# Filling the first two expert tiles from the first four batches, in an alignment and mixture-of-experts kernel

## The chip, the cores and the metric

The kernel runs on one core of a Trainium2 chip. The metric is the device time of one execution in microseconds (us); the time before is a median of three runs.

## The reference, cut to what matters

Eight batches of 100 tokens of width 256 are aligned to 361 context rows each by dynamic time warping. The aligned rows are added to the tokens; attention output and two norms follow, and then each of the 800 tokens goes to two of eight experts.

```python
x = x + align(ctx_1024, layernorm(x))      # per batch: distances, cost recursion, backtrack, scatter-add
# ffn of n = layernorm(x):
h = n + einsum('bsh,oh->bso', _layer_norm(n, ln1_g, ln1_b), attn_w)
t = _layer_norm(h, ln2_g, ln2_b).reshape(-1, H)          # 800 x 256
logits = einsum('th,eh->te', t, gate_w)                  # 800 x 8
top_vals, top_idx = top_k(logits, 2); rw = softmax(top_vals)
for e in range(8):                                       # gate_proj, up_proj: 1024 x 256; down_proj: 256 x 1024
    oe = einsum('ti,hi->th', silu(t @ gate_proj[e].T) * (t @ up_proj[e].T), down_proj[e])
    out = out + comb[:, e:e + 1] * oe                    # comb holds rw at the two chosen experts
x = x + (h + out)
```

## The kernel before

First stage: distances of all batches. Then the cost recursion and the backtrack run as 57 serial steps each on VectorE, from both ends of the path. The middle stage turns the path into a 0/1 matrix by batch pair (four pairs, `g`), multiplies it with the context on TensorE (`expand`), adds the tokens, normalises, does the attention product (`attend`), normalises again and finds each token's two experts (`logits`). After the last pair, ranks by expert are counted with products, the 1,600 choices get slots in tiles of 128, each tile belonging to one expert, and a table of tiles is made; the number of tiles that an expert gets is its count over 128, rounded up, at least one, and the loops skip tiles that are not used. Tile 0 holds expert 0's first 128 choices and is picked from SBUF by products with a 0/1 matrix; every later tile's rows come from memory by an indirect DMA, once the slot list is known. Per tile TensorE does two half tiles of gate and up products (`gate_up`) and two of down products (`down`); down weights sit in a ring of five, and the load of expert 5's waits for the last tile of expert 0, that of expert 6's for the last tile of expert 1, and so on.

Of the kernel before, what the change touches and what calls it, by code (L numbers as in the profile page):

```python
# [10 lines left out]
I32 = mybir.dt.int32  # L11
# [31 lines left out]
DEC_LAST = [(1, 3), (0, 1)]  # L43
# [3 lines left out]
IDLE = 17  # L47
# [3 lines left out]
NT = (TOP * NB * J + NE * (ST - 1)) // ST  # L51
# [6 lines left out]
def align_and_route(nc, x, ctx_t, ctx_n, ln, attn_t, gate_t, gate_proj, up_proj, down_proj, out):  # L58
    with ExitStack() as stack:
# [60 lines left out]
        exit_n = sb("exit_n", [128, W])  # L120
        first_n = sb("first_n", [128, W])
# [42 lines left out]
        table = sb("table", [1, 2, NT + 1], I32)  # L164
        ends_i = sb("ends_i", [1, NE], I32)
        elsewhere = sb("elsewhere", [128, NB])
        first_at = sb("first_at", [128, NB])
# [77 lines left out]
        first = shared[:, n * (ST + 6 * NT) // 2:n * (ST + 6 * NT) // 2 + NB * ST].rearrange("p (b s) -> p b s", b=NB)  # L245
# [118 lines left out]
        def _(sp):  # L364
            load_x(sp, 0)
            load_ctx(sp, 0)
            load_x(sp, 2)
# [30 lines left out]
            for q in range(2):  # L398
                load_gate_up(sp, slice(0, 1), 0, q)
# [25 lines left out]
        def _(pool):  # L425
# [75 lines left out]
            add_shift(1)  # L501
            add_shift(2)
            add_h(0)
            add_shift(3)
            add_h(1)
# [13 lines left out]
            for t in range(1, 4):  # L519
                fetch_rows(t)  # L520
# [28 lines left out]
        def _(act):  # L549
            act.wait_ge(s_pool, 2)  # L550
            nc.scalar.activation(std[:, 1, 0:1], eps[:, 0:1], ACT.Sqrt)
            act.wait_ge(s_pool, POOL_FIRST)
            load_x(act, 1)
# [33 lines left out]
            squares(1)  # L587
            copy_turned_x(2)
            distances(0, 2)
            squares(2)  # L590
            copy_turned_x(3)
            distances(2, 2)
            squares(3)
# [80 lines left out]
            nc.scalar.activation(spans_at[0:NB, :, :], bank[7][0:NB, 0:2 * J].rearrange("p (q j) -> p q j", q=2),  # L674
                                 ACT.Copy).then_inc(s_at, 1)
            act.wait_ge(s_pool, POOL_ALL)
            for g in range(PG):
                act.wait_ge(s_wide, g + 1)
                for c in range(CN):
                    last = nc.scalar.activation(off_centre[0:CROWS[c], g, c, :].rearrange("p (b j) -> p b j", b=2),  # L680
                                                bank[g][0:CROWS[c], 0:4 * J].rearrange("p (b q j) -> p b q j", b=2, q=2)[:, :, 0, :],
                                                ACT.Abs, bias=row_bias[0:CROWS[c], c:c + 1])
                last.then_inc(s_abs, 1)
# [13 lines left out]
            def second_norm(g):  # L697
                act.wait_ge(s_scale, g + 1)
                for b in (2 * g, 2 * g + 1):
                    last = nc.scalar.activation(xn[0:J, b, :], xs[0:J, b, :], ACT.Identity,  # L700
                                                scale=rstd[0:J, 0, b:b + 1], bias=shift[0:J, 0, b:b + 1])
                last.then_inc(s_y, 1)

            def h_deviation(g):
                act.wait_ge(s_hv, g + 1)
                nc.scalar.activation(std[0:J, 2, 2 * g:2 * g + 2], mv[0:J, 2, 2 * g:2 * g + 2, 1],
                                     ACT.Sqrt, bias=eps[0:J, 0:1]).then_inc(s_hdev, 1)

            def third_norm(g):
                act.wait_ge(s_hscale, g + 1)  # L710
# [4 lines left out]

            deviation(0)
            copy_turned(0)
            deviation(1)
            second_norm(0)
            second_norm(1)  # L720
            deviation(2)
            copy_turned(1)
            second_norm(2)
            h_deviation(0)
            deviation(3)
            copy_turned(2)
            copy_turned(3)
            second_norm(3)
            h_deviation(1)
            act.wait_ge(s_exp, PG)  # L730
            third_norm(0)
            third_norm(1)
            h_deviation(2)
            third_norm(2)
            h_deviation(3)
            third_norm(3)
            act.wait_ge(s_dif, 1)
            nc.scalar.activation(tops[0:J, :, :], tops[0:J, :, :], ACT.Sigmoid).then_inc(s_sig, 1)

            def silu(n, q):  # L740
# [3 lines left out]
                nc.scalar.activation(act_g[:, q, :], bank[q][:, :], ACT.Silu).then_inc(s_silu, 1)  # L744

# [17 lines left out]
            load_tile(1, 1)  # L763
            silu(0, 0)
            silu(1, 1)
            load_tile(2, 0)
            with act.Fori(0, (NT - 2) // 2) as i:
                tile(2 * i + 1, 1)
                tile(2 * i + 2, 0)
            with act.If(used > NT - 1):  # L770
                silu(2 * NT - 2, 0)
                silu(2 * NT - 1, 1)

        @block.vector
        def _(dve):
# [68 lines left out]
            square_out(1)  # L844
            square_out(2)
            square_out(3)
            add_halves(2)
            norms_by_row(4)
            square_out(4)
            square_out(5)  # L850
            add_halves(3)
# [16 lines left out]
            nc.vector.tensor_scalar(centre[:, :], way8, (4.0 * NP + 4.0) / KB / KB, -4.0 / KB, ALU.mult, ALU.add)  # L868
            nc.vector.memset(ends_at[:, :], 0.0)
            nc.vector.tensor_scalar(reach[:, :, 0:1], block_at.unsqueeze(1).to_broadcast([128, W + 1, 1]), float(KB - 1), None,  # L870
                                    ALU.is_lt)
            nc.vector.memset(least[:, 0:1], BIG)
            link(nc.vector.tensor_scalar(from_batch[:, :], lanes[:, :], batch16, None, ALU.subtract))
# [85 lines left out]
            for i in reversed(range(W)):  # L959
# [8 lines left out]
                if i == 0:  # L968
                    step(find_passed(*DEC_LAST[0]))
                dve.wait_ge(s_back, W - i)  # L970
                if i:
# [3 lines left out]
            step(find_diags(*DEC_LAST[0]))  # L975
            dve.wait_ge(s_enter, 2 * W + 1)
            link(find_passed(*DEC_LAST[1]))
            link(find_diags(*DEC_LAST[1]))
            count_late(0, 3)
# [3 lines left out]
            link(nc.vector.tensor_tensor(exit_n[:, :], reach_n[:, 0:W], diag_n[:, :], ALU.add))  # L983
# [5 lines left out]
            for g in range(PG):  # L989
                dve.wait_ge(s_abs, g + 1)  # L990
                for c in range(CN):
                    size = bank[g][0:CROWS[c], 0:4 * J].rearrange("p (b q j) -> p b q j", b=2, q=2)[:, :, 1, :]
                    last = nc.vector.tensor_tensor(stage[0:CROWS[c], c, 2 * g:2 * g + 2, :],
                                                   off_centre[0:CROWS[c], g, c, :].rearrange("p (b j) -> p b j", b=2), size,
                                                   ALU.is_le)
                last.then_inc(s_stage, 1)
# [56 lines left out]
            def logits(g):  # L1053
                both, o = (2 * g, 2 * g + 1), slice(2 * g, 2 * g + 2)
                dve.wait_ge(s_hv, g + 1)
                dve.wait_ge(s_read, g + 1)
                dve.wait_ge(s_hdev, g + 1)
# [39 lines left out]
            nc.vector.tensor_tensor(tops[0:J, :, 1], top[0:J, :, 1], top[0:J, :, 0], ALU.subtract).then_inc(s_dif, 1)  # L1097
            dve.wait_ge(s_pick, 1)
            link(nc.vector.tensor_scalar(elsewhere[0:J, :], chosen[0:J, :, 0], 1.0, -BIG, ALU.subtract, ALU.mult))
# [26 lines left out]
            ranks = bank[4][0:J, 0:NB * NE].rearrange("p (b e) -> p b e", b=NB)  # L1126
            dve.wait_ge(s_rank, 1)
            link(nc.vector.tensor_tensor(first_at[0:J, :], ranks[:, :, 0], elsewhere[0:J, :], ALU.add))
            for b in range(0, NB, 2):
                nc.vector.tensor_tensor(first[0:J, b:b + 2, :], first_at[0:J, b:b + 2].unsqueeze(2).to_broadcast([J, 2, ST]),  # L1130
                                        row_no[0:J, :].unsqueeze(1).to_broadcast([J, 2, ST]), ALU.is_equal).then_inc(s_first, 1)
            link(nc.vector.tensor_copy(count[:, :], bank[4][:, NB * NE:NB * NE + NE]))
# [5 lines left out]
            link(nc.vector.tensor_tensor(base[:, :], ends[:, :], tiles[:, :], ALU.subtract))  # L1138
# [459 lines left out]
```

## Time and profile before

| | |
|---|---|
| median of 3 runs | 351.78 us (350.61 to 353.94) |
| profiled execution, its own time | 350.58 us |
| its span | 348.8 us |
| mean granted TensorE clock | 0.918 of full speed |
| busy: PE, DVE, ACT, POOL | 280.4, 170.2, 99.5, 60.1 us |

The span is what the profiler saw between the first and the last instruction; all times in profile rows count from its start. PE is TensorE's products, PEld its weight loads, DVE VectorE, ACT ScalarE, POOL GpSimd. The next rows are from the profile page: the span in 40 equal slices of 8.72 us, busy share in tenths, and the granted clock of TensorE in tenths of full speed. The middle stage lies in slices 13 to 17 (counted from 0), the tiles behind it.

```profile
PE   7983668870003999889489999999999999999992
DVE  3944788879999688887512222122221222211220
PEclk9998599896555999999879999999999999999998
```

### The profile page before, as it was taken

The page shows a single profiled execution, that of the slowest core. Times are in us where ns is not written, and L with a number is a line of the kernel's source. Part 1 is how long each engine was busy: PE and PEld are TensorE (multiplying, and loading weights), DVE is VectorE, ACT ScalarE, POOL GpSimd, SP SyncE. Part 2 cuts the span into 40 slices and gives each one's busy share as a digit, 9 for nine tenths or more (in the row PEclk, how much of TensorE's full clock was granted, in tenths as well). Part 3 has the DMA queues.
Part 4 walks back from the last instruction along what each step waited for, and adds up shares of the span by engine and source line. Part 5 has one row for each costly group of instructions (what it writes and reads, how often), then busy time and mean ns, then how long its engine had stood idle before and what let it go on. Part 6 is the DMA issues. An engine that isn't in the chain of part 4 may idle for free. (4 is left out here: it accounts for less than half of the span.)

```text
span 348.8 us, 6596 instructions
## 1 busy us (share of the span) xinstructions
PE 280.4 (80%) x1932; PEld 247.9 (71%) x1933; DVE 170.2 (49%) x852; ACT 99.5 (29%) x383; POOL 60.1 (17%) x79
## 2 busy tenths in 40 slices
PE   7983668870003999889489999999999999999992
PEld 2762557870002777458379999999999999999991
DVE  3944788879999688887512222122221222211220
ACT  2483134335778546532001010110101101101010
POOL 1720000000000005410212221122211222201111
PEclk9998599896555999999879999999999999999998
DMA  7922989930000000027925699979778666786311
GB/s 186 248 68 69 136 309 333 425 148 0 2 0 3 1 0 2 1 85 224 340 69 161 177 313 302 331 208 297 219 255 263 175 196 199 254 249 181 102 15 17
DMA packets 36239, 57.26 MB, mean 164 GB/s; under 512 B 10021, under 2 KB 17541, under 8 KB 34833
## 3 DMA queue, kind: packets, MB, share of 16 engines
q10 hardware_dynamic: 19818, 32.33, 27.7%
q1 hardware_dynamic: 13376, 20.62, 18.6%
q0 software_dynamic: 3024, 4.07, 7.5%
q8 instruction: 8, 0.13, 0.2%
q14 instruction: 13, 0.11, 0.1%
HBM read 52.09 MB, written 4.91 MB: 163 GB/s over the span
## 5 line engine op out<-in xcount | busy, mean ns | idle before, releaser
L1509 PE MATMUL bank<-big,weights 128*128 128x128 f32 x1024 | 121.2, 277 | 1.5 <-DVE big L1107 1.5
L1509 PEld LDWEIGHTS bank<-big,weights 128*128 128x128 f32 x1024 | 119.4, 194 | 3.1 <-issue 1.4
L1116 DVE TENSOR_TENSOR big<-cost,bank 128x512 f32<-128x512 f32 x32 | 22.0, 687 | 111.1 <-PE bank L1509 67.8
L744 ACT ACTIVATE cost<-bank 128x512 f32<-128x512 f32 x32 | 19.1, 597 | 153.8 <-PE bank L1509 153.8
L1521 PE MATMUL bank<-weights,big 128*128 x256 | 61.0, 381 | 0.3 <-issue 0.2
L1521 PEld LDWEIGHTS bank<-weights,big 128*128 128x128 f32 x256 | 46.1, 190 | 5.9 <-issue 0.9
L1308 PE MATMUL bank<-attn_w,ident 128*128 128x256 f32 x38 | 11.1, 452 | 33.7 <-DVE reach L961 33.7
L513 POOL DMA_INDIRECT cost<-normed_rows,fetch x15 | 14.9, 993 | 118.2 <-PE bank L1496 100.7
L1308 PEld LDWEIGHTS bank<-attn_w,ident 128*128 128x128 f32 x38 | 8.5, 231 | 35.5 <-issue 34.0
L531 POOL DMA_INDIRECT out<-big,target x16 | 25.3, 1583 | 36.5 <-DVE big L1123 32.8
L492 POOL TENSOR_TENSOR xn<-xn,shift_row 100x512 f32<-100x512 f32 x4 | 5.0, 1269 | 116.2 <-ACT xn L700 116.2
L1367 PE MATMUL bank<-cost,ident 128*128 128x138 f32 x38 | 10.0, 350 | 13.1 <-DVE cost L903 13.1
L961 DVE TENSOR_TENSOR_SCAN reach<-stops,below,reach 128x47 f16<-128x47 f16 x57 | 18.0, 315 | 2.0
L903 DVE TENSOR_TENSOR_SCAN cost<-shared,cost,big 128x46 f32<-128x46 f32 x57 | 17.9, 314 | 2.0
L1123 DVE TENSOR_SCALAR big<-bank,slot_w 128x256 f32<-128x256 f32 x16 | 7.7, 484 | 20.7 <-PE bank L1521 20.7
L1242 PE MATMUL bank<-idle 128*128 128x512 bf16 x56 | 15.2, 421 | 3.1 <-DVE xn L1032 1.3
L1367 PEld LDWEIGHTS bank<-cost,ident 128*128 128x128 f32 x38 | 6.6, 215 | 14.7 <-issue 8.3
L657 ACT ACTIVATE big<-reach 128x46 f16<-128x46 f16 x55 | 13.0, 236 | 11.2 <-DVE reach L940 9.7
L651 ACT ACTIVATE shared<-bank 128x138 bf16<-128x138 f32 x19 | 5.5, 287 | 31.1 <-PE bank L1370 31.1
L1107 DVE TENSOR_SCALAR big<-bank,ln_w 128x128 f32<-128x128 f32 x32 | 11.5, 401 | 5.1 <-PE bank L1496 5.0
L1242 PEld LDWEIGHTS bank<-idle 128*128 128x128 bf16 x56 | 5.6, 107 | 10.3 <-issue 2.5
L1267 PE MATMUL bank<-shared,weights 128*114 128x300 f32 x32 | 11.3, 438 | 1.0 <-DMA shared<-ctx_t 1.0
(260 smaller groups left out, 384.1 us busy)
## 6 DMA issues: line engine op xcount, KB each, us to landing
weights<-gate_proj ACTq DMA_DIRECT2D x30, 512.0 KB, 6.0
weights<-up_proj ACTq DMA_DIRECT2D x30, 512.0 KB, 7.0
weights<-down_proj SPq DMA_DIRECT2D x8, 1024.0 KB, 16.0
shared<-ctx_t SPq DMA_DIRECT2D x8, 300.0 KB, 6.5
ctxn<-ctx_n SPq DMA_DIRECT2D x2, 1024.0 KB, 6.1
weights<-gate_proj SPq DMA_DIRECT2D x2, 512.0 KB, 12.0
weights<-up_proj SPq DMA_DIRECT2D x2, 512.0 KB, 13.1
distance_rows<-turned SPq DMA_DIRECT2D x6, 143.8 KB
```

The lines of the kernel that those rows point to most:

```text
L513: pool.indirect_dma_start(row_in[:, t % 2, :], None, normed[:, :], bass.IndirectOffsetOnAxis(ap=fetch[:, t:t + 1], axis=0)).then_inc(s_row ...
L531: pool.indirect_dma_start(out[:, :], bass.IndirectOffsetOnAxis(ap=target[:, t:t + 1], axis=0), scaled[:, t % 2, :], None, compute_op=ALU.a ...
L657: nc.scalar.activation(scrap[:, i, :], reach[:, i, 1:BR + 1], ACT.Copy, accum_out=reach_n[:, i:i + 1]).then_inc(s_reach, 1)
L744: nc.scalar.activation(act_g[:, q, :], bank[q][:, :], ACT.Silu).then_inc(s_silu, 1)
L903: nc.vector.tensor_tensor_scan(cost[:, s + 1, 1:BR + 1], best[:, s, :], big[:, s, :], cost[:, s + 1, 0:1], ALU.min, ALU.add).then_inc(s_ce ...
L961: nc.vector.tensor_tensor_scan(reach[:, i, 1:BR + 2], stops[:, i, :], reach[:, i + 1, 0:BR + 1], below[:, i:i + 1], ALU.max, ALU.min).then ...
L1116: nc.vector.tensor_tensor(hidT[:, q, :, :], act_g[:, q, :].rearrange("p (f j) -> p f j", f=4), bank[2 + q][:, :].rearrange("p (f j) -> p f ...
L1242: nc.tensor.matmul(bank[o][:, :], idle[:, 0:128], idle[:, :], start=True, stop=True)
L1308: nc.tensor.matmul(bank[o][:, 0:256], ident[:, :], attn_w[:, 0, :], start=True, stop=True)
L1367: nc.tensor.matmul(differ[:, 0, :, :], ident[:, :], cost[:, s:s + GC, 0:BR], start=True, stop=False)
L1509: last = nc.tensor.matmul(bank[2 * k + q][:, f * ST:(f + 1) * ST], gate_up_w[:, p, k, c, o:o + 128], tT[:, p, c, :], start=(c == 0), stop= ...
L1521: last = nc.tensor.matmul(bank[6][:, 0:H], hidT[:, q, f, :], down_w[:, bass.ds(at + o, H)], start=(q == 0 and f == 0), stop=(q == 1 and f ...
```

## The change

- Tiles 0 and 1 belong to experts 0 and 1 and hold up to 128 of their tokens of the first four batches (`AHEAD`, `EARLY`). Both are picked from SBUF by products behind the last `attend`; fetched rows begin with tile 2. What is left of experts 0 and 1 gets tiles of its own behind tile 1 (`left`, `ends`). The gate and up weights of both are loaded with the first group of weights.
- Ranks are counted twice: for the first four batches (`early_rank`), and later for all eight.
- The middle stage's order changes: the tokens are put into the accumulator by a product with the identity ahead of `expand` (`start_expanded`) and ScalarE copies the sum out, in place of VectorE's add; `expand` waits by part and not by pair; `logits` takes two pairs at once; products that only kept TensorE busy between `attend` and the tiles are gone, and those ahead of the middle are fewer.
- The last backtrack step (row 0) is left out and its value put in directly (`corner`).
- In the first stage the second load of tokens moves from ScalarE's queue to SyncE's, 15 instead of 17 idle products start the kernel, and some operations of ScalarE, VectorE and TensorE change places.

```diff
 PG = NB // 2
 LAG = [0, 1, 2, 3, 4]
 DEC = [(i, i + 3) for i in range(W - 3, 2, -3)]
-DEC_LAST = [(1, 3), (0, 1)]
+DEC_LAST = (1, 3)
 BIG = 1e30
 EPS = 1e-5
 RING = 5
-IDLE = 17
+IDLE = 15
 SOON = 12
 TOP = 2
 ST = 128
-NT = (TOP * NB * J + NE * (ST - 1)) // ST
+AHEAD = 2
+EARLY = NB // 2
+NT = (TOP * NB * J + AHEAD * ST + NE * (ST - 1)) // ST
 MT = -(-NB * J // ST)
 GW = 2 * HC * F
 DW = FC * H
...
-            for q in range(2):
-                load_gate_up(sp, slice(0, 1), 0, q)
+            for t in range(AHEAD):
+                for q in range(2):
+                    load_gate_up(sp, slice(t, t + 1), t, q)
...
-                if t >= 3:
+                if t >= AHEAD + 2:
...
-            for t in range(1, 4):
+            for t in range(AHEAD, 4):
...
-            load_x(act, 1)
...
+            def copy_expanded(g):
+                act.wait_ge(s_exp, g + 1)
+                nc.scalar.activation(xs[0:J, 2 * g:2 * g + 2, :], bank[4 + g][0:J, :].rearrange("p (b h) -> p b h", b=2),
+                                     ACT.Copy).then_inc(s_x2, 1)
...
+            def early_inputs(t, o):
+                act.wait_ge(s_in_t, t + 1)
+                for c in range(HC):
+                    last = nc.scalar.activation(tT[:, t, c, :], bank[o][:, c * ST:(c + 1) * ST], ACT.Identity,
+                                                scale=ln_w[:, 2, c:c + 1], bias=ln_w[:, 3, c:c + 1])
+                last.then_inc(s_in, 1)
...
+            early_inputs(0, 5)
+            h_deviation(2)
+            early_inputs(1, 1)
+            nc.scalar.activation(std[:, 1, 0:1], eps[:, 0:1], ACT.Silu)
+            third_norm(2)
+            silu(0, 0)
+            third_norm(3)
+            act.wait_ge(s_dif, 1)
+            nc.scalar.activation(tops[0:J, :, :], tops[0:J, :, :], ACT.Sigmoid).then_inc(s_sig, 1)
+            silu(1, 1)
...
-            for i in reversed(range(W)):
+            for i in reversed(range(1, W)):
...
-                dve.wait_ge(s_exp, g + 1)
-                nc.vector.tensor_tensor(two(xs, g), two(xs, g), pair(4 + g), ALU.add).then_inc(s_x2, 1)
...
             expanded(0)
+            scales(0)
             expanded(1)
-            scales(0)
             scales(1)
+            hidden_state(0)
+            hidden_state(1)
             expanded(2)
             scales(2)
-            hidden_state(0)
+            found = logits(0)
+
+            def choose(b, found):
+                o = slice(b, b + EARLY)
+                dve.wait_ge(s_v, found)
+                for k in range(TOP):
+                    last = nc.vector.tensor_tensor(picked[0:J, k, o, :], iota_e[0:J, :].unsqueeze(1).to_broadcast([J, EARLY, NE]),
+                                                   topi[0:J, o, k:k + 1].to_broadcast([J, EARLY, NE]), ALU.is_equal)
+                link(last)
+                nc.vector.tensor_tensor(chosen[0:J, o, :], picked[0:J, 0, o, :], picked[0:J, 1, o, :],
+                                        ALU.add).then_inc(s_pick, 1)
+
+            choose(0, found)
             expanded(3)
-            logits(0)
             scales(3)
-            hidden_state(1)
-            logits(1)
+
+            dve.wait_ge(s_pick, 1)
+            link(nc.vector.tensor_scalar(elsewhere[0:J, :, :], chosen[0:J, 0:EARLY, 0:AHEAD], 1.0, -BIG, ALU.subtract, ALU.mult))
+            early_ranks = bank[4][0:J, 0:EARLY * NE].rearrange("p (b e) -> p b e", b=EARLY)
+            dve.wait_ge(s_rank, 1)
+            nc.vector.tensor_scalar(early_low[0:J, :, :], early_ranks[:, :, 0:AHEAD], float(ST), None, ALU.is_lt)
+            nc.vector.tensor_scalar(not_filled[:, :], bank[4][:, EARLY * NE:EARLY * NE + AHEAD], -float(ST), 0.0, ALU.add, ALU.min)
+            link(nc.vector.tensor_tensor(first_at[0:J, :, :], early_ranks[:, :, 0:AHEAD], elsewhere[0:J, :, :], ALU.add))
+            for e in range(AHEAD):
+                nc.vector.tensor_tensor(first[0:J, e, :, :], first_at[0:J, :, e:e + 1].to_broadcast([J, EARLY, ST]),
+                                        row_no[0:J, :].unsqueeze(1).to_broadcast([J, EARLY, ST]), ALU.is_equal).then_inc(s_first, 1)
...
             hidden_state(2)
-            logits(2)
             hidden_state(3)
-            found = logits(3)
-            dve.wait_ge(s_v, found)
-            for k in range(TOP):
-                last = nc.vector.tensor_tensor(picked[0:J, k, :, :], iota_e[0:J, :].unsqueeze(1).to_broadcast([J, NB, NE]),
-                                               topi[0:J, :, k:k + 1].to_broadcast([J, NB, NE]), ALU.is_equal)
-            link(last)
-            nc.vector.tensor_tensor(chosen[0:J, :, :], picked[0:J, 0, :, :], picked[0:J, 1, :, :],
-                                    ALU.add).then_inc(s_pick, 1)
+            found = logits(2)
+            choose(EARLY, found)
...
+            hidden(0, 0)
+            at = EARLY * NE + NE
+            ranks = bank[4][0:J, at:at + NB * NE].rearrange("p (b e) -> p b e", b=NB)
+            counts = bank[4][:, at + NB * NE:at + NB * NE + NE]
+            dve.wait_ge(s_rank, 2)
+            nc.vector.tensor_tensor(count[:, 0:AHEAD], counts[:, 0:AHEAD], not_filled[:, :], ALU.subtract)
+            link(nc.vector.tensor_copy(count[:, AHEAD:NE], counts[:, AHEAD:NE]))
             link(nc.vector.tensor_tensor(more[:, :, :], count[:, :].unsqueeze(2).to_broadcast([128, NE, MT]),
                                          steps[:, :].unsqueeze(1).to_broadcast([128, NE, MT]), ALU.is_gt))
-            link(nc.vector.tensor_reduce(tiles[:, :], more[:, :, :], AX_X, ALU.add))
-            link(nc.vector.tensor_tensor_scan(ends[:, :], tiles[:, :], zero8[:, :], 0.0, ALU.add, ALU.add))
+            nc.vector.tensor_reduce(tiles[:, :], more[:, :, :], AX_X, ALU.add)
+            nc.vector.tensor_reduce(left[:, 0:AHEAD], more[:, 0:AHEAD, 1:MT], AX_X, ALU.add)
+            link(nc.vector.tensor_reduce(left[:, AHEAD:NE], more[:, AHEAD:NE, :], AX_X, ALU.add))
+            link(nc.vector.tensor_tensor_scan(ends[:, :], left[:, :], zero8[:, :], float(AHEAD), ALU.add, ALU.add))
...
+            hidden(1, 1)
...
+            hidden(2, 0)
...
+            def start_expanded(g):
+                nc.tensor.matmul(bank[4 + g][0:J, :].rearrange("p (b h) -> p b h", b=2), ident[0:J, 0:J],
+                                 xs[0:J, 2 * g:2 * g + 2, :], start=True, stop=False)
+
             pe.wait_ge(s_small, 48)
-            pe.wait_ge(s_back, W - 10)
-            keep_awake(14)
+            pe.wait_ge(s_fold, 4)
+            pe.wait_ge(s_back, W - 16)
+            for g in range(PG):
+                start_expanded(g)
+            pe.wait_ge(s_back, W - 5)
+            keep_awake(4)
+            pe.wait_ge(s_back, W - 2)
+            keep_awake(2)
+            pe.wait_ge(s_enter, 2 * W - 1)
+            keep_awake(2)
...
+            def rank(n, o):
+                at = o + n * NE
+                nc.tensor.matmul(bank[4][0:J, o:at], before[0:J, 0:J], chosen_f[:, 0:n * NE], start=True, stop=False)
+                for d in range(1, n):
+                    nc.tensor.matmul(bank[4][0:J, o + d * NE:at], ones[0:J, 0:J], chosen_f[:, 0:(n - d) * NE],
+                                     start=False, stop=(d == n - 1))
+                for b in range(n):
+                    last = nc.tensor.matmul(bank[4][:, at:at + NE], ones[0:J, :], chosen_f[:, b * NE:(b + 1) * NE],
+                                            start=(b == 0), stop=(b == n - 1))
+                last.then_inc(s_rank, 1)
+
+            def early_rank():
+                pe.wait_ge(s_pick, 1)
+                rank(EARLY, 0)
...
             expand(0)
-            expand(1)
+            expand(1, 0, 1)
             turn_expanded(0)
-            expand(2)
+            expand(1, 1)
             attend(0)
             turn_expanded(1)
-            expand(3)
+            expand(2, 0, 1)
             attend(1)
+            expand(2, 1)
+            expand(3, 0, 1)
             turn_expanded(2)
+            expand(3, 1)
+            attend(2)
+            early_rank()
             turn_expanded(3)
-            attend(2)
             attend(3)
-            stay_awake(18, 1)
-            pe.wait_ge(s_h, PG)
-            stay_awake(7, 1)
-            pe.wait_ge(s_hscale, PG)
-            stay_awake(6, 1)
-
-            pe.wait_ge(s_pick, 1)
-            chosen_f = chosen[0:J, :, :].rearrange("p b e -> p (b e)")
-            nc.tensor.matmul(bank[4][0:J, 0:NB * NE], before[0:J, 0:J], chosen_f, start=True, stop=False)
-            for d in range(1, NB):
-                nc.tensor.matmul(bank[4][0:J, d * NE:NB * NE], ones[0:J, 0:J], chosen_f[:, 0:(NB - d) * NE],
-                                 start=False, stop=(d == NB - 1))
-            for b in range(NB):
-                last = nc.tensor.matmul(bank[4][:, NB * NE:NB * NE + NE], ones[0:J, :], chosen_f[:, b * NE:(b + 1) * NE],
-                                        start=(b == 0), stop=(b == NB - 1))
-            last.then_inc(s_rank, 1)
-            stay_awake(3, 3)
-
-            pe.wait_ge(s_t, PG)
-            for g in range(PG):
-                pe.wait_ge(s_first, g + 1)
-                for b in (2 * g, 2 * g + 1):
+
+            pe.wait_ge(s_t, PG // 2)
+            for e, o in ((0, 5), (1, 1)):
+                pe.wait_ge(s_first, e + 1)
+                for b in range(EARLY):
                     for c in range(HC):
-                        last = nc.tensor.matmul(bank[7][:, c * ST:(c + 1) * ST], zs[0:J, b, c * 128:(c + 1) * 128],
-                                                first[0:J, b, :], start=(b == 0 and c == 0), stop=(b == NB - 1 and c == HC - 1))
-            last.then_inc(s_in_t, 1)
-            stay_awake(3, 3)
+                        last = nc.tensor.matmul(bank[o][:, c * ST:(c + 1) * ST], zs[0:J, b, c * 128:(c + 1) * 128],
+                                                first[0:J, e, b, :], start=(b == 0 and c == 0),
+                                                stop=(b == EARLY - 1 and c == HC - 1))
+                last.then_inc(s_in_t, 1)
...
+            pe.wait_ge(s_read, 3)
             gate_up(0, 0, 0, 1)
+            pe.wait_ge(s_pick, 2)
+            rank(NB, EARLY * NE + NE)
+            pe.wait_ge(s_in, 2)
+            gate_up(1, 1, 0, 1)
+            down(0, 0, 0, 0)
+            gate_up(2, 0, 1, 1)
             mark_tokens()
-            gate_up(1, 1, 0, 1)
+            down(1, 1, 0, 0)
+            gate_up(3, 1, 1, 1)
+            mark_weights()
+            turn_in(2, 0, 1)
+            down(2, 0, 1, DW)
...
```

## Rows read from the trace of the kernel before

**Rows 1.** Timeline, PE and SP's queue: start, duration, engine, line, operation, tiles, count.
```profile
203.17 1.89 PE L1521 MATMUL bank<-weights,big 128*128 x8
205.10 32.90 SPq L396 DMA_DIRECT2D weights<-down_proj  x3
215.96 0.35 SPq L396 DMA_DIRECT2D weights<-down_proj  x1
```

**Rows 2.** Timeline, PE, starts of tiles 0, 2, 3; between them tile 1's rows.
```profile
159.19 3.84 PE L1509 MATMUL bank<-big,weights 128*128 128x128 f32 x32 [0.48 <-DVE big L1107]
174.79 0.69 PE L1496 MATMUL bank<-ident,cost 128*128 128x128 f32 x2 [4.99 <-DMA cost<-normed_rows,fetch]
...
188.78 3.73 PE L1509 MATMUL bank<-big,weights 128*128 128x128 f32 x32
...
199.60 3.73 PE L1509 MATMUL bank<-big,weights 128*128 128x128 f32 x32
```

**Rows 3.** Timeline, VectorE: the choices of all eight batches.
```profile
152.36 0.23 DVE L1094 TENSOR_TENSOR chosen<-picked 100x64 bf16<-100x64 f32 x1
```

More of the change, by code:

```diff
@@ L163, in align_and_route @@
         tile_w = sb("tile_w", [128, NT])
-        table = sb("table", [1, 2, NT + 1], I32)
+        table = sb("table", [1, 2, NT + 2], I32)
         ends_i = sb("ends_i", [1, NE], I32)
-        elsewhere = sb("elsewhere", [128, NB])
-        first_at = sb("first_at", [128, NB])
+        elsewhere = sb("elsewhere", [128, EARLY, AHEAD])
+        first_at = sb("first_at", [128, EARLY, AHEAD])
+        early_low = sb("early_low", [128, EARLY, AHEAD])
+        low_move = sb("low_move", [128, EARLY, AHEAD])
+        not_filled = sb("not_filled", [128, AHEAD])
+        back = sb("back", [128, AHEAD])
+        left = sb("left", [128, NE])
         row_no = sb("row_no", [128, ST])
@@ L244, in align_and_route @@
         in_tile = half[:, n * (ST + 5 * NT):n * (ST + 6 * NT)].rearrange("p (n t) -> p n t", n=n)
-        first = shared[:, n * (ST + 6 * NT) // 2:n * (ST + 6 * NT) // 2 + NB * ST].rearrange("p (b s) -> p b s", b=NB)
+        first = shared[:, n * (ST + 6 * NT) // 2:n * (ST + 6 * NT) // 2 + AHEAD * EARLY * ST].rearrange("p (e b s) -> p e b s", e=AHEAD, b=EARLY)
         s_idle = sem("idle_ready")
@@ L366, in _ @@
             load_ctx(sp, 0)
+            load_x(sp, 1)
             load_x(sp, 2)
@@ L501, in _ @@
             add_shift(1)
+            add_h(0)
+            add_h(1)
             add_shift(2)
-            add_h(0)
             add_shift(3)
-            add_h(1)
             add_h(2)
@@ L587, in _ @@
             squares(1)
+            squares(2)
             copy_turned_x(2)
+            squares(3)
             distances(0, 2)
-            squares(2)
             copy_turned_x(3)
             distances(2, 2)
-            squares(3)
             distances(4, 2)
@@ L761, in tile @@
                         load_tile(t + 2, p)
-            load_tile(1, 1)
-            silu(0, 0)
-            silu(1, 1)
             load_tile(2, 0)
-            with act.Fori(0, (NT - 2) // 2) as i:
-                tile(2 * i + 1, 1)
+            silu(2, 0)
+            silu(3, 1)
+            load_tile(3, 1)
+            with act.Fori(0, (NT - AHEAD) // 2) as i:
                 tile(2 * i + 2, 0)
-            with act.If(used > NT - 1):
-                silu(2 * NT - 2, 0)
-                silu(2 * NT - 1, 1)
+                tile(2 * i + 3, 1)
         @block.vector
@@ L868, in _ @@
             nc.vector.tensor_scalar(centre[:, :], way8, (4.0 * NP + 4.0) / KB / KB, -4.0 / KB, ALU.mult, ALU.add)
+            nc.vector.tensor_scalar(corner[:, :], way8, 2.0 * PAD / KB, 2.0, ALU.mult, ALU.add)
             nc.vector.memset(ends_at[:, :], 0.0)
@@ L967, in _ @@
                         find_diags(i0, i1).then_inc(s_diag, 1)
-                if i == 0:
-                    step(find_passed(*DEC_LAST[0]))
                 dve.wait_ge(s_back, W - i)
-                if i:
+                if i > 1:
                     halo(i)
@@ L974, in _ @@
             dve.wait_ge(s_v, done[0])
[L975 to L979, printed above, removed]
+            dve.wait_ge(s_enter, 2 * W - 1)
+            link(find_passed(*DEC_LAST))
+            link(find_diags(*DEC_LAST))
+            count_late(*DEC_LAST)
             dve.wait_ge(s_v, done[0])
@@ L982, in _ @@
             dve.wait_ge(s_diags, W - 3)
-            link(nc.vector.tensor_tensor(exit_n[:, :], reach_n[:, 0:W], diag_n[:, :], ALU.add))
+            nc.vector.tensor_tensor(exit_n[:, 0:1], corner[:, :], reach_n[:, 1:2], ALU.subtract)
+            link(nc.vector.tensor_tensor(exit_n[:, 1:W], reach_n[:, 1:W], diag_n[:, 1:W], ALU.add))
             link(nc.vector.scalar_tensor_tensor(first_n[:, :], reach_n[:, 1:W + 1], 3.0, exit_n[:, :], ALU.mult, ALU.add))
@@ L989, in _ @@
             for g in range(PG):
-                dve.wait_ge(s_abs, g + 1)
                 for c in range(CN):
[L992 to L996, printed above, removed]
+                    dve.wait_ge(s_abs, g * CN + c + 1)
+                    size = bank[2 + g // 2][0:CROWS[c], g % 2 * 2 * J:(g % 2 + 1) * 2 * J].rearrange("p (b j) -> p b j", b=2)
+                    nc.vector.tensor_tensor(stage[0:CROWS[c], c, 2 * g:2 * g + 2, :],
+                                            off_centre[0:CROWS[c], g, c, :].rearrange("p (b j) -> p b j", b=2), size,
+                                            ALU.is_le).then_inc(s_stage, 1)
             def two(a, g):
@@ L1053, in logits @@
             def logits(g):
[L1054 to L1057, printed above, removed]
+                both, o = range(2 * g, 2 * g + 4), slice(2 * g, 2 * g + 4)
+                dve.wait_ge(s_hv, g + 2)
+                dve.wait_ge(s_read, g + 2)
+                dve.wait_ge(s_hdev, g // 2 + 1)
                 link(nc.vector.reciprocal(rstd[0:J, 2, o], std[0:J, 2, o]))
@@ L1124, in scale @@
                                         ALU.mult).then_inc(s_o, 1)
[L1126 to L1131, printed above, removed]
@@ L1140, in _ @@
                                          tile_no[0:1, :].unsqueeze(2).to_broadcast([1, NT, NE]), ALU.is_le))
+            nc.vector.tensor_tensor(low_move[0:J, :, :], early_low[0:J, :, :],
+                                    back[0:J, :].unsqueeze(1).to_broadcast([J, EARLY, AHEAD]), ALU.mult)
+            nc.vector.scalar_tensor_tensor(place[0:J, :, :], base[0:J, :].unsqueeze(1).to_broadcast([J, NB, NE]),
+                                           float(ST), ranks, ALU.mult, ALU.add)
             link(nc.vector.tensor_reduce(tile_e[0:1, :], passed[0:1, :, :], AX_X, ALU.add))
-            nc.vector.tensor_scalar(table[:, 0, 0:NT], tile_e[0:1, :], float(NE - 1), None, ALU.min)
+            nc.vector.tensor_scalar(table[:, 0, AHEAD:NT], tile_e[0:1, AHEAD:NT], float(NE - 1), None, ALU.min)
@@ L1143, in _ @@
+            nc.vector.scalar_tensor_tensor(place[0:J, 0:EARLY, 0:AHEAD], low_move[0:J, :, :], float(ST),
+                                           place[0:J, 0:EARLY, 0:AHEAD], ALU.mult, ALU.add)
+            nc.vector.tensor_tensor(place[0:J, EARLY:NB, 0:AHEAD], place[0:J, EARLY:NB, 0:AHEAD],
+                                    not_filled[0:J, :].unsqueeze(1).to_broadcast([J, EARLY, AHEAD]), ALU.subtract)
             link(nc.vector.tensor_scalar(wrap[0:1, :], tile_e[0:1, :], float(RING), -float(RING * DW), ALU.is_ge, ALU.mult))
-            nc.vector.scalar_tensor_tensor(table[:, 1, 0:NT], tile_e[0:1, :], float(DW), wrap[0:1, :],
+            nc.vector.scalar_tensor_tensor(table[:, 1, AHEAD:NT], tile_e[0:1, AHEAD:NT], float(DW), wrap[0:1, AHEAD:NT],
@@ L1145, in _ @@
                                            ALU.mult, ALU.add).then_inc(s_table, 1)
-            link(nc.vector.scalar_tensor_tensor(place[0:J, :, :], base[0:J, :].unsqueeze(1).to_broadcast([J, NB, NE]),
-                                                float(ST), ranks,
-                                                ALU.mult, ALU.add))
             for k in range(TOP):
@@ L1219, in tile @@
                         scale(t - 1, 1 - p)
-            inputs(1, 1)
-            whole_tile(1, 1)
-            whole_tile(2, 0)
-            with dve.Fori(1, (NT - 2) // 2) as i:
-                tile(2 * i + 1, 1)
+            scale(0, 0)
+            inputs(2, 0)
+            hidden(3, 1)
+            with dve.Fori(0, (NT - AHEAD) // 2) as i:
                 tile(2 * i + 2, 0)
+                tile(2 * i + 3, 1)
             with dve.If(used > NT - 1):
-                hidden(2 * NT - 2, 0)
-                scale(NT - 2, 0)
-                hidden(2 * NT - 1, 1)
                 scale(NT - 1, 1)
-            with dve.Else():
-                with dve.If(used > NT - 2):
-                    scale(NT - 2, 0)
         @block.tensor
@@ L1284, in _ @@
             dots(0)
+            dots(1)
             turn_x(1)
-            dots(1)
             turn_norms(0)
@@ L1387, in _, with expand @@
             for b in range(NB):
-                last = nc.tensor.matmul(bank[b // 2][:, b % 2 * 2 * J:(b % 2 + 1) * 2 * J], spread[0:NB, b, :],
-                                        spans_at[0:NB, :, :], start=(b % 2 == 0), stop=(b % 2 == 1))
-                if b % 2:
+                for q in range(2):
+                    last = nc.tensor.matmul(bank[2 * q + b // 4][:, b % 4 * J:(b % 4 + 1) * J], spread[0:NB, b, :],
+                                            spans_at[0:NB, q, :], start=(b % 4 == 0), stop=(b % 4 == 3))
+                if b % 4 == 3:
                     last.then_inc(s_wide, 1)
-            keep_awake(4, 7)
-            def expand(g):
-                pe.wait_ge(s_stage, g + 1)
-                for c in range(CN):
+            def expand(g, c0=0, c1=CN):
+                for c in range(c0, c1):
+                    pe.wait_ge(s_stage, g * CN + c + 1)
                     pe.wait_ge(s_cn[c], 16)
@@ L1400, in expand @@
                         last = nc.tensor.matmul(bank[4 + g][0:J, b % 2 * H:(b % 2 + 1) * H], stage[0:CROWS[c], c, b, :],
-                                                ctxn[0:CROWS[c], c, b, :],
-                                                start=(c == 0 and b % 2 == 0), stop=(c == CN - 1 and b % 2 == 1))
-                last.then_inc(s_exp, 1)
+                                                ctxn[0:CROWS[c], c, b, :], start=False, stop=(c == CN - 1 and b % 2 == 1))
+                if c1 == CN:
+                    last.then_inc(s_exp, 1)
             def turn_expanded(g):
@@ L1515, in down @@
                 if q == 0:
-                    pe.wait_ge(s_ready, expert(t) + 1)
+                    pe.wait_ge(s_ready, (t if isinstance(t, int) else expert(t)) + 1)
                     if not isinstance(t, int) or t >= 1:
@@ L1546, in tile @@
                         down(2 * t - 1, 1, t - 1, place_of(t - 1))
-            with pe.Fori(0, (NT - 2) // 2) as i:
-                tile(2 * i + 1, 1, i + 1, i + 1)
-                tile(2 * i + 2, 0, i + 2, i + 2)
+            with pe.Fori(0, (NT - AHEAD) // 2) as i:
+                tile(2 * i + 2, 0, i + 2, i + 1)
+                tile(2 * i + 3, 1, i + 2, i + 2)
             with pe.If(used > NT - 1):
-                pe.wait_ge(s_in, NT)
-                gate_up(2 * NT - 2, 0, 1, NT // 2)
-                down(2 * NT - 3, 1, NT - 2, place_of(NT - 2))
-                gate_up(2 * NT - 1, 1, 1, NT // 2)
-                down(2 * NT - 2, 0, NT - 1, place_of(NT - 1))
                 down(2 * NT - 1, 1, NT - 1, place_of(NT - 1))
-            with pe.Else():
-                with pe.If(used > NT - 2):
-                    down(2 * NT - 3, 1, NT - 2, place_of(NT - 2))
 def kernel(x, ctx_1024, L0_ffn_ln1_g, L0_ffn_ln1_b, L0_ffn_attn_w, L0_ffn_ln2_g, L0_ffn_ln2_b,
```

72 lines of the change are left out of this document (30 added, 42 removed).

## The prediction

> From the expert tiles to the end TensorE sets the pace: tile 2 starts at 188.78 us, tile 3 at 199.60, so one tile costs 10.82 us [rows 2]. Ahead of that a serial chain on VectorE bounds the kernel, the routing of all eight batches, and then the trip of tile 1's rows through memory.
>
> What the change adds is a tile. The transfer of expert 5's down weights waits for expert 0's last tile and goes out as the sixth down product (tile 2) ends, expert 6's one tile later [rows 1]: expert 0 has three tiles, expert 1 one. Tile 1 will now hold only expert 1's tokens of the first four batches; the rest needs a tile of its own: 17 instead of 16, plus 10.8 us. Expert 0 most likely fills tile 0 and keeps three.
>
> What it removes: tiles 0 and 1 no longer wait for the second half's routing (choices at 152.36) [rows 3], nor tile 1 for fetched rows (4.99 us idle) [rows 2]. Halving the chain, with the residual add off VectorE and one path step less, I estimate tile 0's start at 147 us instead of 159.19. Between tile 0 and tile 2 lie 29.6 us now [rows 2]; four half tiles (21.6) and the new rank and mark products, with the fetch behind them, leave about 25.5. So tile 2 starts near 172.5, 16.3 us earlier; less 10.8 for the extra tile, 5.5 us remain: about 346 us.
>
> The strongest way to the other side is a fourth tile for expert 0 too, if tile 0 comes out badly filled, which gives 356 us.
>
> I predict 346 us, range 339 to 353; faster by over 1% 0.64, within 1% 0.18, slower 0.18.

## The result, and the profile after

The changed kernel takes 339.53 us (median of 4 runs, 338.88 to 340.90) against 351.19 us before (349.96 to 353.94): the ratio is 0.966, with a 95% interval of 0.960 to 0.973. It is faster by 11.7 us; 346 was predicted. The profiled execution after took 340.90 us with a span of 339.1, that before 350.58 with 348.8, so the two traces differ by 9.7 us. Executions over 1.5% above the fastest of the same kernel, at a lower granted clock, are left out of all medians and ratios in this document.

First the page after: the span in 40 slices, here of 8.48 us.

```profile
PE   8992758891003889799949999999999999999992
DVE  3964888848999967787632112221222212221220
PEclk9998599858555899989979999999999999999997
```

The tiles now begin in slice 17. The next rows are the timeline of TensorE in the changed kernel from the picking of tiles 0 and 1 to tile 3 (start, duration, engine, line, operation, tiles, count; in brackets the idle time before it and what ended it). L1558 with x32 is half a tile of gate and up products, L1570 half a tile of down products, L1545 turns fetched rows, L1518 and L1526 are the products for the list of slots and for the slots' weights.

```profile
146.14 4.25 PE L1510 MATMUL bank<-shared,ctxn 100*128 100x128 f32 x32
...
150.23 3.74 PE L1558 MATMUL bank<-big,weights 128*128 128x128 f32 x32
...
154.36 3.82 PE L1558 MATMUL bank<-big,weights 128*128 128x128 f32 x32
...
159.74 3.73 PE L1558 MATMUL bank<-big,weights 128*128 128x128 f32 x32
...
165.54 3.73 PE L1558 MATMUL bank<-big,weights 128*128 128x128 f32 x32
...
170.35 0.66 PE L1526 MATMUL bank<-shared 100*128 100x66 bf16 x16 [1.08 <-DVE shared L1233]
...
174.94 0.69 PE L1545 MATMUL bank<-ident,cost 128*128 128x128 f32 x2 [3.93 <-DMA cost<-normed_rows,fetch]
...
175.43 3.05 PE L1570 MATMUL bank<-weights,big 128*128 128x256 f32 x8
...
178.31 3.73 PE L1558 MATMUL bank<-big,weights 128*128 128x128 f32 x32
...
189.17 3.73 PE L1558 MATMUL bank<-big,weights 128*128 128x128 f32 x32
```

Against [rows 2]: tile 0 starts at 150.23 instead of 159.19, tile 2 at 178.31 instead of 188.78, 10.5 us earlier, and a tile still costs 10.86 (189.17 less 178.31). What did not move is the arrival of fetched rows: TensorE gets them at 174.94 here and at 174.79 before, 22.8 and 22.4 us behind the last choices (rows below), only that they are tile 2's now and were tile 1's then. From tile 2's start to the end of the span it takes 160.8 us here and 160.0 before, so of the 10.5 us some 0.8 are lost again.

The timeline of VectorE and of SyncE's queue after, to be laid beside [rows 3] and [rows 1]:

```profile
140.86 0.19 DVE L1113 TENSOR_TENSOR chosen<-picked 100x32 bf16<-100x32 f32 x1
...
152.14 0.19 DVE L1113 TENSOR_TENSOR chosen<-picked 100x32 bf16<-100x32 f32 x1
```

```profile
205.51 22.02 SPq L405 DMA_DIRECT2D weights<-down_proj  x3
211.63 0.36 SPq L405 DMA_DIRECT2D weights<-down_proj  x1
```

The first four batches' choices stand at 140.86, but all eight are known no earlier than before (152.14 against 152.36). For these two executions that is in part chance: the cost recursion begins 2.4 us sooner here (33.9 against 36.3), the wait behind it is 3.3 us longer (last section), and from the backtrack's first scan to the last choices it takes 71.96 instead of 73.05 us. Distances from the last choices on are therefore safer to compare than the times themselves. Expert 6's load now follows expert 5's by 6 us, about the time of one load (they land in 4.9 to 9.3 us), where a whole tile lay between them before: behind tile 1, expert 1 has no tile left.

Why the fetch is not sooner shows in the timeline of four engines, ahead of its issue:

```profile
161.44 0.66 ACTq L367 DMA_DIRECT2D weights<-gate_proj  x1
162.19 2.22 ACTq L367 DMA_DIRECT2D weights<-up_proj  x1
...
163.31 0.57 PE L1518 MATMUL bank<-shared 100*128 100x44 bf16 x16
...
164.59 0.55 ACTq L367 DMA_DIRECT2D weights<-gate_proj  x1
165.23 0.57 ACTq L367 DMA_DIRECT2D weights<-up_proj  x1
165.90 0.60 ACT L761 ACTIVATE cost<-bank 128x512 f32<-128x512 f32 x1 [7.26 <-issue]
166.53 0.69 DVE L1153 TENSOR_TENSOR big<-cost,bank 128x512 f32<-128x512 f32 x1 [3.01 <-ACT cost L761]
167.14 0.19 DVE L1220 COPY part<-bank 128x44 f32<-128x44 f32 x1
...
168.67 1.18 POOL L523 DMA_INDIRECT cost<-normed_rows,fetch  x1 [19.70 <-DVE fetch L1222]
```

The slot products end at 163.9. VectorE reads them only at 167.14, because tile 1's product (L1153) stands ahead in its order, and that waits for ScalarE, which issues tile 2's weight loads from 161.44 to 165.80 ahead of it.

### The profile page after: what moved, and what is told of

The parts are those of the page before. It is cut to its first block, busy times and chain, and to the rows that moved or that the text cites. A ratio compares the mean times of both kernels' runs of the same rounds, so it can differ in the third digit from the quotient of the medians.

```text
span 339.1 us, 6530 instructions
## 1 busy us (share of the span) xinstructions
PE 277.4 (82%) x1895; PEld 245.4 (72%) x1896; DVE 166.6 (49%) x848; ACT 103.6 (31%) x391; POOL 59.6 (18%) x78
## 3 DMA queue, kind: packets, MB, share of 16 engines
q0 software_dynamic: 2976, 3.93, 7.5%
## 4 chain that ended last, share of the span: by engine, by line
issue 37%; DVE 22%; PE 14%; DMA 9%; POOL 8%; ACT 5%; ACTq 2%; SPq 1%; POOLq 0%; DVEq 0%
POOL out L541 6%; DVE reach L989 5%; DMA out<-big,target 5%; DVE cost L931 3%; DVE below L971 2%; DVE reach L968 2%; POOL cost L523 2%; DMA cost<-normed_rows,fetch 2%; PE bank L1444 2%; DMA xs<-x 1%; DVE cost L926 1%; PE bank L1299 1%; ACTq L367 1%; PE bank L1510 1%; DVE shared L927 1%
## 5 line engine op out<-in xcount | busy, mean ns | idle before, releaser
L1558 PE MATMUL bank<-big,weights 128*128 128x128 f32 x1024 | 119.6, 275 | 0.0
L1558 PEld LDWEIGHTS bank<-big,weights 128*128 128x128 f32 x1024 | 118.2, 192 | 0.9
L1153 DVE TENSOR_TENSOR big<-cost,bank 128x512 f32<-128x512 f32 x32 | 22.0, 687 | 107.1 <-PE bank L1558 69.4
L1570 PE MATMUL bank<-weights,big 128*128 (+1 forms) x256 | 62.3, 387 | 0.6 <-issue 0.6
L1570 PEld LDWEIGHTS bank<-weights,big 128*128 128x128 f32 x256 | 47.0, 194 | 6.3 <-issue 1.0
L523 POOL DMA_INDIRECT cost<-normed_rows,fetch x14 | 14.0, 998 | 109.8 <-PE bank L1545 89.8
L541 POOL DMA_INDIRECT out<-big,target x16 | 25.3, 1583 | 37.2 <-DVE big L1160 33.5
L1406 PE MATMUL bank<-xs,ident 100*100 100x512 f32 x8 | 6.5, 992 | 29.7 <-DVE reach L989 29.7
L1406 PEld LDWEIGHTS bank<-xs,ident 100*100 100x100 f32 x8 | 2.1, 283 | 33.3 <-issue 33.3
L671 ACT ACTIVATE shared<-shared 128x46 f16<-128x46 f16 x54 | 12.1, 225 | 0.0
L1444 PE MATMUL bank<-ctxn,turned 128*100 128x256 f32 (+1 forms) x48 | 11.3, 380 | 0.6 <-DVE turned L1019 0.6
L1144 DVE TENSOR_SCALAR big<-bank,ln_w 128x128 f32<-128x128 f32 x28 | 10.1, 401 | 2.5 <-PE bank L1545 2.5
```

Of the source, the lines that this page charges most:

```text
L541: pool.indirect_dma_start(out[:, :], bass.IndirectOffsetOnAxis(ap=target[:, t:t + 1], axis=0), scaled[:, t % 2, :], None, compute_op=ALU.a ...
L1153: nc.vector.tensor_tensor(hidT[:, q, :, :], act_g[:, q, :].rearrange("p (f j) -> p f j", f=4), bank[2 + q][:, :].rearrange("p (f j) -> p f ...
L1444: last = nc.tensor.matmul(bank[4 + g][0:J, b % 2 * H:(b % 2 + 1) * H], stage[0:CROWS[c], c, b, :], ctxn[0:CROWS[c], c, b, :], start=False, ...
L1558: last = nc.tensor.matmul(bank[2 * k + q][:, f * ST:(f + 1) * ST], gate_up_w[:, p, k, c, o:o + 128], tT[:, p, c, :], start=(c == 0), stop= ...
L1570: last = nc.tensor.matmul(bank[6][:, 0:H], hidT[:, q, f, :], down_w[:, at + o:at + o + H] if isinstance(at, int) else down_w[:, bass.ds(at ...
```

## The experiments

Theory A: the time is set by when tile 2's rows arrive; the gain is one more tile of products put ahead of an arrival that stayed where it was. Theory B: it is set by TensorE's unbroken work from tile 0's start; the gain is those 9 us carried to the end. Theory C: the first stage carries a large part.

Executions differ by some us ahead of the middle stage (last section), so beside the medians this table takes from each trace the last choices, the turn of the first fetched rows, tile 2's start and the distance from the first to the last of these three. Each ratio is to the kernel before in the same set of runs; the medians come from three sets.

| kernel | median, us | ratio to before (95%) | choices | rows | tile 2 | choices to tile 2 |
|---|---|---|---|---|---|---|
| before | 351.19 | 1 | 152.36 | 174.79 | 188.78 | 36.4 |
| changed | 339.53 | 0.966 (0.960 to 0.973) | 152.14 | 174.94 | 178.31 | 26.2 |
| list sooner | 336.41 | 0.957 (0.949 to 0.966) | 151.03 | 171.34 | 174.91 | 23.9 |
| fetch later | 341.37 | 0.971 (0.965 to 0.976) | 147.84 | 173.88 | 177.78 | 29.9 |
| one tile ahead | 343.63 | 0.980 (0.971 to 0.989) | 152.69 | 172.56 | 186.18 | 33.5 |
| late start | 344.41 | 0.984 (0.974 to 0.994) | 152.83 | 181.19 | 185.50 | 32.7 |
| 17 tiles | 349.63 | 0.998 (0.993 to 1.002) | 149.72 | 172.70 | 176.58 | 26.9 |
| first stage alone | 347.88 | 0.988 (0.983 to 0.993) | 149.27 | 171.60 | 186.70 | 37.4 |

The profiled executions of "one tile ahead" and "late start" took 348.67 and 348.20 us, more than the medians. From tile 2 to the end they take 160.7 and 160.9 us, like the changed kernel's 160.8, so that excess lies ahead of tile 2, and of their traces only distances within the stretch are used.

### The list of slots sooner

```diff
-            hidden(2, 0)
             dve.wait_ge(s_marks, 1)
             ...
             nc.vector.tensor_scalar(empty[:, :], slot_t[:, :], 0.0, behind[:, :], ALU.is_equal, ALU.mult)
+            hidden(2, 0)
```

> The changed kernel with one operation moved: VectorE's product of tile 1's first half stands behind the list of slots and not ahead of it. Theory A (tile 2 starts when its fetched rows arrive; the gain of the change is one more tile of products put ahead of that arrival): the list is ready 3 us sooner, the rows arrive near 172 instead of 174.9 us, tile 2 starts near 175.3 instead of 178.3, and the time is 336.5 us (339.5 less 3). Theory B (the gain is tile 0's start, 9 us earlier, carried to the end by TensorE's unbroken work): tile 2 starts as before near 178, 339.5 us.

Timeline of GpSimd and TensorE:

```profile
164.28 1.18 POOL L523 DMA_INDIRECT cost<-normed_rows,fetch  x1 [16.08 <-DVE fetch L1220]
```

```profile
171.34 0.69 PE L1544 MATMUL bank<-ident,cost 128*128 128x128 f32 x2 [2.05 <-DMA cost<-normed_rows,fetch]
...
174.91 3.73 PE L1557 MATMUL bank<-big,weights 128*128 128x128 f32 x32
```

336.41 us, as A expected. From the last choices the fetch goes out 3.3 us sooner (13.25 us behind them instead of 16.53) and tile 2 starts 2.3 us sooner. TensorE still waits 2.05 us for the rows. So in the changed kernel the rows set tile 2's start. The trace gives 2.3 of the 3.1 us by which the medians differ; the rest lies ahead of the middle stage and is not this edit's.

### The fetch later

```diff
             pool.wait_ge(s_index, 1)
+            pool.wait_ge(s_table, 2)
```

> The changed kernel, but GpSimd fetches rows only when the weights of all slots are ready, 4.0 us after the list of slots (171.74 against 167.76 us in the trace). Theory A (the arrival of tile 2's rows sets the start of tile 2): rows arrive near 179 instead of 174.9, tile 2 starts 4 us later, 343.5 us. Theory B (TensorE's unbroken work from tile 0's start sets it): the 4 us fall into slack, 339.5 us.

```profile
173.88 0.69 PE L1546 MATMUL bank<-ident,cost 128*128 128x128 f32 x2 [7.27 <-DMA cost<-normed_rows,fetch]
...
177.78 4.02 PE L1559 MATMUL bank<-big,weights 128*128 128x128 f32 x32
```

From choices to tile 2 it takes 29.9 instead of 26.2 us: 3.8 of the 4.0 us arrive, as A says, and TensorE's wait grows from 3.93 to 7.27. The median moved only 1.8 us up (341.37), half-way between A's 343.5 and B's 339.5, and the intervals of the two kernels overlap; in this execution the choices stand 4.3 us sooner than in the changed kernel's (147.84 and 152.14). So the times alone do not decide here, and the distance, from one execution of each kernel, speaks for A.

### Only one tile ahead of the rows

```diff
             down(0, 0, 0, 0)
-            gate_up(2, 0, 1, 1)
             mark_tokens()
-            down(1, 1, 0, 0)
-            gate_up(3, 1, 1, 1)
             mark_weights()
             turn_in(2, 0, 1)
+            gate_up(2, 0, 1, 1)
+            down(1, 1, 0, 0)
+            gate_up(3, 1, 1, 1)
             down(2, 0, 1, DW)
```

On VectorE `hidden(2, 0)` moves behind `inputs(2, 0)`.

> The changed kernel, but tile 1's products stand behind the arrival of tile 2's rows; only tile 0's run ahead of it, as early as in the changed kernel. The list of slots comes 3 us sooner here, as in the run that moves it alone. Theory A: one tile's worth of products moves behind the arrival, tile 2 starts near 184 us (rows at 172, then two gate and up halves and two down halves, 11.4 us), and the time is about 345 us, 8 to 9 above the run that only has the list sooner. Theory B: tile 0 starts as early as ever, so little is lost: 339 to 341 us.

```profile
172.56 0.69 PE L1544 MATMUL bank<-ident,cost 128*128 128x128 f32 x2 [3.82 <-DMA cost<-normed_rows,fetch]
173.05 6.26 PE L1557 MATMUL bank<-big,weights 128*128 128x128 f32 x32
...
186.18 3.73 PE L1557 MATMUL bank<-big,weights 128*128 128x128 f32 x32
```

343.63 us, 7.2 above the kernel with the list sooner, from which it differs in where tile 1's products stand; in the traces tile 2 comes 9.6 us later behind the choices (33.5 against 23.9). Of these, 2.5 us are not more products but slower ones: the first half tile behind the wait took 6.26 us, at a granted clock of 0.56, where others take 3.73. Tile 0 starts early here too, and that alone keeps nothing: the 2.9 us left against before (33.5 against 36.4) are about what the rows came sooner behind the choices (19.9 against 22.4). B is refuted.

### Tile 0 at its old time

```diff
-            gate_up(0, 0, 0, 1)
             pe.wait_ge(s_pick, 2)
             rank(NB, EARLY * NE + NE)
+            pe.wait_ge(s_match, 1)
+            gate_up(0, 0, 0, 1)
+            mark_tokens()
...
             gate_up(2, 0, 1, 1)
-            mark_tokens()
```

The first three `hidden` and `silu(0, 0)` move back in their engines' order to fit.

> The changed kernel, but the first gate and up products wait until the first part of the match matrix of all eight batches is there (near 159.5 us, where tile 0 started before the change); two tiles still stand ahead of the fetched rows. Theory A: rows arrive near 173, the two tiles' products end only near 182, so tile 2 starts near 182.3 and the time is about 343.5 us: 4 of the 9 us are lost, the rest was slack. Theory B: all 9 us are lost, 348.5 us.

```profile
160.20 6.00 PE L1557 MATMUL bank<-big,weights 128*128 128x128 f32 x32 [6.33 <-DVE shared L1211]
...
183.70 1.97 PE L1569 MATMUL bank<-weights,big 128*128 128x256 f32 x8 [2.10 <-DVE big L1160]
185.50 3.74 PE L1557 MATMUL bank<-big,weights 128*128 128x128 f32 x32
```

344.41 us, near the 343.5 of A and far from the 348.5 of B. In the trace 6.5 us are lost behind the choices (32.7 against 26.2), more than A's 4. Two costs there A had not counted: 2.3 us in the first half tile (6.00 instead of 3.74, at a granted clock of 0.61, behind 6.33 us of idle) and 2.10 of waiting for slot weights. Part of them is made up: the rows no longer hold TensorE, and the down products behind them take 1.97 instead of 3.05 us. Whether the shorter executions pay these costs too, no trace shows. So the early start is needed to fit two tiles ahead of the rows; it is the room, and tile 1 is what fills it.

### Seventeen tiles

```diff
+            link(nc.vector.tensor_scalar(left[:, 1:2], left[:, 1:2], 1.0, None, ALU.add))
             link(nc.vector.tensor_tensor_scan(ends[:, :], left[:, :], zero8[:, :], float(AHEAD), ALU.add, ALU.add))
```

> The changed kernel with an empty second tile for expert 1, 17 tiles in all, which is what the prediction had counted on. One tile is 10.86 us in the steady stretch, so both theories expect 339.5 plus 10.9, about 350.4 us, with 17 x 64 products of gate and up.

The costliest group (busy us, mean ns):

```profile
L1559 PE MATMUL bank<-big,weights 128*128 128x128 f32 x1088 | 127.1, 276 | 0.0
```

1088 products are 17 times 64; the changed kernel and the one before both show 1024. 349.63 us: by the medians the extra tile costs 10.1 us, in the traces 10.3 (171.1 us from tile 2 to the end instead of 160.8), and it takes back nearly the whole gain.

### The first stage alone

The kernel before, with the change's edits to loads, squares, sums and distance products of the first stage, and none of the rest.

```diff
-IDLE = 17
+IDLE = 15
...
             load_ctx(sp, 0)
+            load_x(sp, 1)
             load_x(sp, 2)
...
             squares(1)
+            squares(2)
             copy_turned_x(2)
+            squares(3)
```

> The kernel before with the change's first stage alone: the second load of tokens on the other queue, 15 idle products, the squares, sums and distance products in the changed order. The first scan of the cost recursion stands at 36.26 us in the trace of before and at 33.9 to 34.7 in the five traces with the changed first stage. Theory A (the 10.5 us between the two starts of tile 2 carry the gain; the first stage gives about 2): first scan near 34.4, time 349.5 us. Theory C (the first stage carries a large part, and the traces understate it): 346 us or less. If the 36.26 was one late execution: 351.3, no change.

Its scans in the cost recursion (count, duration ns, first and last start us):

```profile
L902 DVE TENSOR_TENSOR_SCAN cost<-shared,cost,big x57: 308/314/317, 34.4 to 71.2; 128x46 f32<-128x46 f32 x57
```

347.88 against 351.87 us in the same set of runs: 4.0 us less, between A's 349.5 and C's 346. The trace shows 1.9 us of it (first scan at 34.4 instead of 36.26); another 1.3 us is a shorter wait behind the recursion, which differs between executions whatever the code (last section). The distance from choices to tile 2 is not shorter here than before (37.4 and 36.4), so the 10.2 us found there are not the first stage's: C holds for a part of the gain at most, and not for the main one. The change's other edits ahead of the choices, the shorter backtrack and the new order of the middle stage, had no run of their own; by the 71.96 and 73.05 us above they are worth 1.1 us at most in these two traces, and in two of the other kernels that have them the stretch takes 73.3 us.

## Why the prediction was wrong

- **Main cause of the gain.** The list of slots needs the choices of all eight batches, and the rows fetched with it reach TensorE no sooner behind these than before (22.8 us, before 22.4). Before, three groups of products (each a half tile of gate and up, or of down) stood ahead of that arrival, all of tile 0; now six do, of tiles 0 and 1. So from the arrival to tile 2's start it takes 3.4 instead of 14.0 us, and from the last choices to tile 2 26.2 instead of 36.4, 10.2 less. That this is nearly a whole tile (10.86 us) is partly chance: the three groups that moved take about 8.9 us at the steady pace, and most of the rest is the turn of the fetched rows, which holds up TensorE's next products for 0.5 instead of 1.7 us. Two kernels in which the list stands ahead of tile 1's product on VectorE differ only in where tile 1's products stand: ahead of the rows, the distance is 23.9 us and the time 336.4; behind them, with tile 0 as early, 33.5 and 343.6 (2.5 of these 33.5 are a half tile at a granted clock of 0.56).
- **The step that failed: a 17th tile.** The prediction held that tile 1 would take expert 1's tokens of four batches and the rest would need another tile, for 10.8 us. That expert 1 had one tile before was read rightly from the loads of down weights. But the number of tiles does not say how many tokens are in one or from which batches; half of them were assumed to come late. The reference's choices, counted for these inputs, give expert 1 six of 1,600, all in the first four batches. Both kernels run 1,024 gate and up products, 16 tiles. With a 17th tile put in, empty, the kernel took 349.6 us: the price was about right (10.1 us more than without) and the tile was not there.
- **The term that was mis-sized: tile 2's start.** It was put at 172.5 us and came at 178.31, 10.5 us earlier than before and not 16.3. Tile 0 began at 150.2, not 147: from 142.96 on TensorE works without a gap, on the last attention products and then on the picking of both tiles (4.25 us), and these stand ahead of tile 0's first product. From there to tile 2 it took 28.1, not 25.5: the prediction hid the fetch behind TensorE's work, and TensorE waited 3.93 us for it. The list was held up behind tile 1's product on VectorE, which waited for ScalarE's weight loads; with that product moved behind the list, the fetch left 3.3 us sooner behind the last choices, tile 2 came 2.3 us sooner, and the time was 336.4 us instead of 339.5.
- **The two errors partly cancelled**: 10.8 us too many for the tile, 5.8 us too much hoped for at tile 2's start. Without the tile the same sum would have said about 335; with both errors put right it says 341. That 346 came as near to 339.5 as it did is luck.
- **What held.** Faster was the likeliest side; a tile costs what the trace of before showed (10.82 us there, 10.86 after); expert 0 filled tile 0 (145 of its 308 choices are in the first four batches) and kept three tiles.
- **A part without a term.** The first stage had none. Put alone into the kernel before it gave 347.9 against 351.9 us (ratio 0.983 to 0.993); the trace accounts for 1.9 us of these 4.0, a recursion that begins at 34.4 instead of 36.3 us. How much of it the full change keeps is open: its median gain, 11.7 us with an uncertainty of 2.3, is 2.3 more than the 9.4 found from the last choices on (10.2 up to tile 2, less 0.8 lost behind it), and in the profiled executions a longer wait behind the recursion (5.4 instead of 2.1 us) ate the earlier start.

## What to carry to other kernels

When a transfer that the rest waits for cannot come sooner, look for work that can be made ready without it and put it ahead; price it as that work's time, up to the idle time and the head start, and check both bounds. Before adding padded groups to a sum, count the members from the reference and its inputs: how many groups there are does not show how full they are. When a dependent list is late, look at what stands ahead of it in its engine's order, not only at its inputs.

## What the runs showed of the hardware

The stretch from the cost recursion to the path differs between executions of the same code. VectorE's wait there for ScalarE's signs, which follow TensorE's choice products (waited for, total us, times, longest), in the kernel before, in the changed one and in the changed one with the rows' fetch held back by 4 us:

```profile
DVE shared L885 <- ACT stops L652: 2.1, 1, 2.1
```

```profile
DVE shared L913 <- ACT stops L660: 5.4, 1, 5.4
```

```profile
DVE shared L914 <- ACT stops L661: 0.8, 1, 0.8
```

And the busy times by engine, granted clock (the number before the last two), DMA share and GB/s from 60 to 72 us, same order:

```profile
60.00:72.00 12.00, 10.91 (x78) 10.51 (x78) 10.77 (x80) 3.87 (x16) 0.00 (x0) 0.86 1.02 421
```

```profile
60.00:72.00 12.00, 10.91 (x66) 10.70 (x66) 10.54 (x76) 4.04 (x17) 0.00 (x0) 0.71 1.04 414
```

```profile
60.00:72.00 12.00, 10.82 (x91) 10.41 (x91) 10.76 (x78) 5.67 (x24) 0.00 (x0) 1.00 1.04 412
```

At a granted clock of 1.00, 0.86 and 0.71 the wait is 0.8, 2.1 and 5.4 us; the eight traces all fall on this line (1.00: 0.8 three times; 0.86: 2.1 twice; 0.71 to 0.74: 5.4 three times), and all three waits occur among the six kernels whose code is the same up to there. Below full, TensorE spent part of the stretch at the lower of its two levels, 1.2 GHz instead of 2.4: in the same 12 us it did 78 and 66 products instead of 91; VectorE's serial steps, which look as if they bounded the stage alone, then stand up to 4.6 us longer. The Trainium skill's page "TensorE: Matmul & The Clock Gate", Part 1, gives the clock two states in a kernel like this, which keeps one core busy, and reports that the same kernel does another number of its first products at the lower one from run to run; the traces agree, with 0.71 and 1.00 in the same stretch of the same code.

The clock also fell in waits for rows. The first half tile of gate and up products behind such a wait took 5.17 us in the kernel before (4.99 us of idle ahead, granted clock 0.72 from 176.5 to 181.5 us) and 6.26 with tile 1's products put back behind the rows (3.82 us of idle ahead, 0.56 from 173.1 to 179.1), against 3.73 at 1.00.

The first three fetches of 128 rows of 1 KB landed in 6.2, 7.4 and 4.5 us in the changed kernel while gate and up weights were being loaded, against a median of 3.1 us over all its fetches. The Trainium skill's page "DMA: Bandwidth & Descriptors", section "Latency and other measured facts", has the memory's access time grow under load; the trace agrees in direction, though the 16 DMA engines were 98% busy from 170.4 to 174.9 us and no run here separates the two. Priced by that median, the fetch that TensorE waits for, the first, would be 3.1 us short.
